# Whole-batch, double-buffered matrix transfers and half-row local products in a chunked state-space recurrence

**Trace summary.** The page is one execution under the profiler, slowest core; times in us unless marked ns, Lnnn a source line. Parts: engine busy times, 40 slices in busy tenths (PEclk is TensorE's granted clock), DMA queues, the critical chain, the costliest instruction groups (busy, mean ns, idle before and its releaser), DMA issues. The chain is left out here.

```text
span 1366.7 us, 32073 instructions
## 1 busy us (share of the span) xinstructions
PE 1083.5 (79%) x7724; PEld 774.9 (57%) x7725; DVE 728.8 (53%) x2733; ACT 470.9 (34%) x1569; POOL 584.0 (43%) x862
## 2 busy tenths in 40 slices
PE   5787878878781298898998999556777777899897
PEld 2444444444440176676776777454566656577775
DVE  4667666666753376656656656403333333455554
ACT  2444444443440032232232232122222222266664
POOL 4656666665657023123123123142222222077776
PEclk9989888998975599999999999778989888899999
DMA  5222222222221544544544544634443444277776
GB/s 166 82 84 81 92 77 83 86 84 85 77 84 54 192 139 155 171 136 155 167 137 149 168 136 156 157 92 114 113 114 104 108 107 110 80 204 209 202 208 172
DMA packets 186391, 173.93 MB, mean 127 GB/s; under 512 B 81670, under 2 KB 156839, under 8 KB 186024
## 3 DMA queue, kind: packets, MB, share of 16 engines
q1 hardware_dynamic: 172296, 133.50, 32.6%
q0 software_dynamic: 12288, 33.57, 8.0%
q10 hardware_dynamic: 1760, 6.30, 1.2%
HBM read 92.54 MB, written 80.74 MB: 127 GB/s over the span
## 5 line engine op out<-in xcount | busy, mean ns | idle before, releaser
L1058 PE MATMUL psYE<-W,XTE 128*128 x576 | 161.7, 404 | 10.0 <-issue 3.6
L456 PE MATMUL psU<-WIN,XT 128*128 128x512 f32 x256 | 157.1, 747 | 0.0
L1441 PE MATMUL psM<-TM,US 128*128 128x160 f32 x512 | 96.7, 341 | 71.4 <-ACT YL L1360 56.1
L1296 POOL COPY US<-U 128x512 f32 (+1 forms) x64 | 67.9, 1066 | 194.0 <-PE psM L1441 193.9
L291 POOL DMA_INDIRECT rows<-XN,posu x128 | 128.1, 1001 | 46.7 <-issue 36.0
L1593 POOL DMA_INDIRECT G<-results,pos x128 | 126.3, 987 | 39.6 <-issue 38.1
L888 POOL TENSOR_TENSOR DT<-XR,own 128x512 f32<-128x512 f32 x80 | 84.5, 1056 | 134.6 <-ACT XR L924 134.6
L1624 PE MATMUL psO<-WO,YT 128*128 128x256 f32 x512 | 125.0, 387 | 13.8 <-DVE O L1687 13.6
L1441 PEld LDWEIGHTS psM<-TM,US 128*128 128x128 f32 x512 | 84.6, 219 | 73.5 <-issue 73.5
L1416 DVE TENSOR_TENSOR U<-psC,YL 128x512 f32 (+1 forms) x64 | 64.0, 1040 | 116.1 <-PE psC L1474 116.1
L1058 PEld LDWEIGHTS psYE<-W,XTE 128*128 128x128 f32 x576 | 100.1, 194 | 41.1 <-issue 30.9
(11 more groups left out here) (196 smaller groups left out, 2211.7 us busy)
## 6 DMA issues: line engine op xcount, KB each, us to landing
XE<-rows SPq DMA_DIRECT2D x144, 128.0 KB, 2.0
results<-YE SPq DMA_DIRECT2D x144, 128.0 KB, 1.9
DL<-stash_d SPq DMA_DIRECT2D x64, 256.0 KB, 2.8
stash_d<-Dsq SPq DMA_DIRECT2D x48, 256.0 KB, 2.1
X<-in_x SPq DMA_DIRECT2D x64, 128.0 KB, 2.1
partial<-acc SPq DMA_DIRECT2D x64, 128.0 KB, 2.2
TM<-responses SPq DMA_DIRECT2D x128, 64.0 KB, 2.8
R<-partial SPq DMA_DIRECT2D x62, 128.0 KB
```

The source lines that it names most:

```text
L456: last = nc.tensor.matmul(psU[q][:], XT[:, q, k, :], WIN[:, k, :], start=(k == 0), stop=(k == KD - 1))
L1058: last = nc.tensor.matmul(psY[q][:], XTE[:, q, k, :], W[:, k, bass.ds(col, D)], start=(k == 0), stop=(k == KD - 1))
L1296: nc.gpsimd.tensor_copy(US[:, j, :, :].rearrange("p i (c b) -> p i c b", b=BATCH), src.rearrange("p (b c) i -> p i c b", b=BATCH)).then_in ...
L1441: last = nc.tensor.matmul(psM[j % 2][:, i // 2, (i % 2) * MW:(i % 2 + 1) * MW], US[:, j, i, :], TM[:, j, i, :], start=True, stop=True, ski ...
```

**Timings so far.**

| what | value |
|---|---|
| time, median of 3 runs | 1380.04 us (1371.11 to 1380.87) |
| the profiled execution: time, span | 1369.47 us, 1366.7 us |
| mean granted TensorE clock in the span | 0.90 |
| PE busy / DVE / ACT / POOL | 1083.5 / 728.8 / 470.9 / 584.0 us |
| 1000 to 1050 us of the span: PE busy, DMA share, granted clock | 41.91 us, 0.42, 0.86 |
| transfers of that stretch, from issue to landing (median): QGR, TM, DL, YB | 2.6, 2.8, 2.7, 2.0 us |

**Reference program.**

```python
x = L0_attn_x                       # (8, 1024, 256)
xn = _layernorm(x, axis=-1)
# recurrent branch, on xn
u = _rmsnorm(xn, norm_w) @ Win + b_in            # 512 channels
u = conv(u, conv_w, 4 taps, causal, per channel) + conv_b
def step(hc, u_t):
    hc = jnp.einsum('bdr,drs->bds', hc, A) + u_t[:, :, None] * Bv[None]
    y = jnp.einsum('bds,ds->bd', hc, Cv)
    return (hc, y)
_, ys = jax.lax.scan(step, h0, u.transpose(1, 0, 2))
recurrent = ys.transpose(1, 0, 2) @ Wout + b_out + xn
# expert branch, on xn: softmax over 16 experts, the best two, two shared experts
return x + recurrent + experts(xn)
```

**Patch.** In the recurrence, TM and DL get two buffers each, and a batch's Toeplitz matrices come in two transfers instead of eight, its scan matrices in one instead of four. They are issued two batches ahead. TM loses its zero blocks: each of a pair's two channels becomes a product of its own, over 64 of the 128 rows, with 80 columns, written to a PSUM bank of its own. The state-input matrices are kept without zeros, at half the size, and `place` is one copy a batch, behind the four copies of PSUM. The output matrices YB are loaded as before, in eight transfers a batch into one buffer. In the prologue, the first outputs move from GpSimd to VectorE and into the first batch, and GpSimd sums the offsets before it gathers the second batch. Smaller parts: two memsets go, and a few semaphores are merged.

```diff
-MW = P + 2 * NST
+MW = T + NST
...
-        QG = sb("QG", [P, 2, GB * CG // 2, 2, NST])
+        QG = sb("QG", [P, 2, GB * PG4, NST])
...
-        TM = sb("TM", [P, GB, PG4, MW])
-        QGR = sb("QGR", [P, 2, GB, PG4, 2 * NST])
+        TM = sb("TM", [P, 2, GB, PG4, MW])
+        QGR = sb("QGR", [P, 2, GB, PG4, NST])
         US = sb("US", [P, GB, PG4, P])
         YL = sb("YL", [P, 2, GB, PG4, P])
         QS = sb("QS", [P, GB, PG4, 2 * NST])
         HX = sb("HX", [P, 2, GB, BATCH + P])
-        DL = sb("DL", [P, SCANS, GB, P])
+        DL = sb("DL", [P, 2, SCANS, GB, P])
+        RT = DL[:, 1, 0, 0:2, :]
         YB = sb("YB", [P, GB, CG, T])
-        RT = sb("RT", [P, 2, P])
-        FT = sb("FT", [P, 2, KI, P])
         KC = sb("KC", [P, KI, 2])
...
-        s_clear = sem("re_toeplitz_then_carry_cleared")
+        s_clear = sem("re_carry_cleared")
+        s_T = sems("re_toeplitz", 2)
+        s_Qs = sems("re_state_input_matrices", 2)
+        s_D = sems("re_scan_matrices", 2)
...
-            def toeplitz(k, j):
+            def toeplitz(k, q):
                 for e in range(2):
-                    sp.dma_start(TM[e * T:(e + 1) * T, j, :, e * T:(e + 1) * T],
-                                 bass.AP(table, k * (GB * CG * P) + j * (CG * P) + e * P,
-                                         [[1, T], [2 * P, PG4], [1, T]])).then_inc(s_T[j], 16)
+                    sp.dma_start(TM[e * T:(e + 1) * T, q, :, :, 0:T].rearrange("p j i c -> p (j i) c"),
+                                 bass.AP(table, k * (GB * CG * P) + e * P, [[1, T], [2 * P, GB * PG4], [1, T]])).then_inc(s_T[q], 16)
             def state_input_matrices(k, q):
                 sp.dma_start(QGR[:, q, :, :, :].rearrange("p j i s -> p (j i s)"),
                              stash_q[at(k), :, :].rearrange("a p c -> p (a c)")).then_inc(s_Qs[q], 16)
-            def scan_matrices(k, l):
-                sp.dma_start(DL[:, l, :, :], stash_d[at(k), l, :, :, :].rearrange("a p j c -> p (a j) c")).then_inc(s_D[l], 16)
+            def scan_matrices(k, q):
+                sp.dma_start(DL[:, q, :, :, :].rearrange("p l j c -> p l (j c)"),
+                             stash_d[at(k), :, :, :, :].rearrange("a l p j c -> p (a l) (j c)")).then_inc(s_D[q], 16)
...
             state_input_matrices(0, 0)
+            toeplitz(0, 0)
+            sp.dma_start(ident[:], t["ident"]).then_inc(s_c, 16)
             state_input_matrices(1, 1)
             for s in range(2):
                 for e in range(2):
                     sp.dma_start(heads[2 * s + e:2 * s + e + 1, :],
                                  U[e * T + s:e * T + s + 1, :, :].rearrange("p n d -> p (n d)")).then_inc(s_heads, 16)
-            sp.wait_ge(s_clear, 1)
-            for j in range(GB):
-                toeplitz(0, j)
-            for l in range(SCANS):
-                scan_matrices(0, l)
+            scan_matrices(0, 0)
             sp.wait_ge(s_clearY, 1)
             output_matrices(0)
+            channel_responses()
             first_inputs()
-            channel_responses()
-            for j in range(GB):
-                wait_apart(sp, s_main, j + 1, s_passed)
-                toeplitz(1, j)
+            toeplitz(1, 1)
             sp.wait_ge(s_rtc, 2)
...
+            scan_matrices(1, 1)
...
             def body(k, q, more, n):
                 if more >= 2:
-                    wait_apart(sp, s_Qc, GB * (k + 1), s_passed)
+                    wait_apart(sp, s_Qc, k + 1, s_passed)
                     state_input_matrices(k + 2, q)
+                    wait_apart(sp, s_main, GB * (k + 1), s_passed)
+                    toeplitz(k + 2, q)
+                    wait_apart(sp, s_lev, SCANS * (k + 1), s_passed)
+                    scan_matrices(k + 2, q)
                 if more >= 1:
-                    for j in range(GB):
-                        wait_apart(sp, s_lev, SCANS * k + j + 1, s_passed)
-                        scan_matrices(k + 1, j)
-                        if more >= 2:
-                            wait_apart(sp, s_main, GB * (k + 1) + j + 1, s_passed)
-                            toeplitz(k + 2, j)
                     wait_apart(sp, s_car, GB * (k + 1), s_passed)
                     output_matrices(k + 1)
...
-            for k in range(2):
-                for j in range(GB):
-                    gather(k, j)
...
-            first_outputs()
+            for j in range(GB):
+                gather(0, j)
+            pool.wait_ge(s_off, 16 * 2 * KI)
+            for l in range(7):
+                a = l % 2
+                nc.gpsimd.tensor_tensor(BT[:, 1 - a, :, 0:KLEN], BT[:, a, :, 0:KLEN], BT[:, a, :, (1 << l):KLEN + (1 << l)],
+                                        ALU.add).then_inc(s_bt, 1)
+                pool.wait_ge(s_bt, l + 1)
+            for j in range(GB):
+                gather(1, j)
...
-            def place(k, q, j, n):
-                if j == 0:
-                    act.wait_ge(s_Qs[q], 16 * n)
-                if not isinstance(k, int) or k > 0:
-                    act.wait_ge(s_main, GB * (k - 1) + j + 1)
-                nc.scalar.activation(TM[:, j, :, P:MW], QGR[:, q, j, :, :], ACT.Copy).then_inc(s_Qc, 1)
+            def place(k, q, loads):
+                act.wait_ge(s_Qs[q], 16 * loads)
+                if not isinstance(k, int) or k > 1:
+                    act.wait_ge(s_main, GB * (k - 1))
+                nc.scalar.activation(TM[:, q, :, :, T:MW].rearrange("p j i s -> p (j i) s"),
+                                     QGR[:, q, :, :, :].rearrange("p j i s -> p (j i) s"), ACT.Copy).then_inc(s_Qc, 1)
             def local(k, q, j):
                 act.wait_ge(s_main, GB * k + j + 1)
                 if not isinstance(k, int) or k > 0:
                     act.wait_ge(s_qT, k)
-                src = psM[j % 2][:, :, 0:2 * MW].rearrange("p a (b c) -> p a b c", c=MW)
-                nc.scalar.activation(QS[:, j, :, :].rearrange("p (a b) s -> p a b s", a=2), src[:, :, :, P:MW], ACT.Copy).then_inc(s_q, 1)
+                src = psM[j % 2][:, :, 0:PG4 * MW].rearrange("p e (i c) -> p e i c", c=MW)
+                nc.scalar.activation(QS[:, j, :, :].rearrange("p i (e s) -> p e i s", e=2), src[:, :, :, T:MW], ACT.Copy).then_inc(s_q, 1)
                 if not isinstance(k, int) or k > 1:
                     act.wait_ge(s_U, GB * (k - 2) + j + 1)
-                nc.scalar.activation(YL[:, q, j, :, :].rearrange("p (a b) c -> p a b c", a=2), src[:, :, :, 0:P],
+                nc.scalar.activation(YL[:, q, j, :, :].rearrange("p i (e c) -> p e i c", e=2), src[:, :, :, 0:T],
                                      ACT.Copy).then_inc(s_YL, 1)
...
-            act.wait_ge(s_c, 16)
-            act.wait_ge(s_clear, 1)
-            for j in range(GB):
-                place(0, 0, j, 1)
+            place(0, 0, 1)
+            place(1, 1, 1)
             for j in range(GB):
                 local(0, 0, j)
-                place(1, 1, j, 1)
             turned(0, 0)
             act.wait_ge(s_rt, 2)
             for w in range(2):
                 nc.scalar.activation(RT[:, w, :], psC[w][:, 0, :], ACT.Copy).then_inc(s_rtc, 1)
-            act.wait_ge(s_rt, 4)
-            for w in range(2):
-                nc.scalar.activation(FT[:, w, :, :], psC[w][:], ACT.Copy).then_inc(s_rtc, 1)
             def body(k, q, more, n):
                 if more >= 1:
                     for j in range(GB):
                         local(k + 1, 1 - q, j)
-                        if more >= 2:
-                            place(k + 2, q, j, n + 1 - q)
+                if more >= 2:
+                    place(k + 2, q, n + 1 - q)
+                if more >= 1:
                     turned(k + 1, 1 - q)
...
-            nc.vector.memset(TM[:], 0.0).then_inc(s_clear, 1)
...
+            def first_outputs():
+                dve.wait_ge(s_bt, 7)
+                dve.wait_ge(s_rt, 4)
+                last = P - BATCH
+                tokens = (slice(0, last), 0), (slice(last, P), T)
+                for j in range(KI):
+                    for part, b in tokens:
+                        op = nc.vector.tensor_scalar(FX[:, 1, j, part], psC[0][:, j, part], KC[:, j, 0:1],
+                                                     BT[:, 1, j, b:b + 1], ALU.mult, ALU.add)
+                op.then_inc(s_fx, 1)
+                for j in range(KI):
+                    for part, b in tokens:
+                        nc.vector.tensor_scalar(FX[:, 0, j, part], psC[0][:, j, part], KC[:, j, 1:2],
+                                                BT[:, 1, j, b + 1:b + 2], ALU.mult, ALU.add)
+                dve.wait_ge(s_fx, 1)
+                for j in range(KI):
+                    op = nc.vector.scalar_tensor_tensor(FX[:, 1, j, :], psC[1][:, j, :], KC[:, j, 1:2], FX[:, 1, j, :],
+                                                        ALU.mult, ALU.add)
+                op.then_inc(s_fx, 1)
             def body(k, q, more, n):
                 for l in range(SCANS):
```

(109 more changed lines are left out.)

**After the run.** The edit saved 4.8% of the run time.

The changed kernel takes 1312.33 us (1305.8 to 1315.02) against 1379.69 us: a ratio of 0.9515, 95% interval 0.9469 to 0.9561, so 67 us less.

The account below looks back on a forecast made before the run. It took TensorE, held up once a batch by the QGR wait, as the bound, then the loop through YB. Fifteen periods at 4 us less make 60 us, prologue about even, gain rounded down to 54: 1326 us, range 1303 to 1374.

Parts of the forecast that it names:

- fifteen periods at 4 us less: Recurrence loop: fifteen batch periods each 4 us shorter make 60 us, rounded down to a gain of 54.
- The step on the wait for QGR: Recurrence loop: TensorE idles 3.92 us before the fourth local product because `place` waits for QGR; the change removes this wait.
- the loop through YB: Recurrence loop, YB's single buffer: issues 6.01 us, landing 2.0, carried products 4.7, plus 0.4 to first issue; about 13.3 us.
- allowance for longer transfers in the same queue: SyncE's queue in the loop: batch time allowed as 14.2 us, instead of about 13.3, for longer transfers sharing it.
- The loop's new period: Recurrence loop after the change: a batch takes about 13.3 us, with 14.2 allowed.
- The half-row products: Local products, 16 matmuls a group instead of 8: near 1.2 us if halves overlap, two chances in three; otherwise 2.0 us.
- The prologue "about even": Prologue before the loop: its time is left about even by the change.

**Why the prediction was right, and where its steps were off.**

**Main cause.** A period runs from one batch's first scan level to the next batch's. The fourteen periods of the loop after the first batch fell from 17.25 to 12.56 us in the mean, 65.7 us in all, because two limits that lay beside each other were lifted at once. One was ScalarE's order: `place`, standing among the copies out of PSUM, waited for a transfer that SyncE issued late, and TensorE waited for those copies 2.7 to 4.2 us in thirteen of the fourteen periods, 47.0 us in all, and then worked at the lower clock for a while. The other was SyncE's queue: 21 issues and the waits between them took 16.0 to 16.9 us of each batch. With only `place` moved in the kernel before, it took 1361.1 us and the loop's period was 16.46 us, as TensorE then waited for the output matrices behind SyncE's queue. With the change made but `place` left among the copies it took 1368.24 us, at 16.84 us a period. The order alone is worth 20 us of the whole time, all of the change but the order 13, both together 67; in the fourteen periods of the profiled executions 11.1, 5.8 and 65.7 us.

**The forecast, 1326 us in a range from 1303 to 1374, faster: right, in part by luck.** 1312.33 us lies inside, and the gain was 67 us where I had put 54. The sum took fifteen periods at 4 us less; measured were fourteen at 4.7. It had taken the period before from two batches as 18.15 us, where the mean is 17.25, and allowed 14.2 us for the new one, which is 12.56: two errors that partly cancel. And it counted on one wait alone. That the same change also cut SyncE's queue from 21 issues a batch to 12, without which most of the gain stays away, was no term of it.

**The step on the wait for QGR: right, but only half the cause.** The prediction held that TensorE's idle time of 3.9 us comes from `place` waiting for QGR, which SyncE issues behind the eight YB transfers, and took the loop through YB (8 issues, landing, carried products) as the limit that is left, with an allowance for longer transfers in the same queue. It did not add up SyncE's whole batch. With the issues of TM and DL in eight and four pieces the queue was nearly as long as the period, so moving `place` alone, which by the prediction's reasoning should have given nearly the whole gain, gave 20 us of the 67.

**The loop's new period: 12.57 us, where I had 13.3 and allowed 14.2.** The carried products and the transposes between them take 4.2 us at full clock (1004.82 to 1009.03), not 4.7, and SyncE's longer transfers cost the path nothing. The YB loop is 0.44 us from the next scan level's start, when the carried products are done, to the first issue, 5.89 us of issues, about 2.0 of landing and 4.2 of products, 12.5 us: as long as TensorE's own work, which fills the period (174.00 us busy of 174). No wait for YB is seen in the loop, so TensorE's own work is what bounds it now; the transfers would allow almost no less.

**The half-row products: the doubt was decided well.** The question was whether two products over different 64 rows overlap in the array; the prediction gave it two chances in three. In turns, 16 matmuls take 1.05 us from the group's start to the next instruction; with the four products of the upper half ahead of the four of the lower, 1.56 us, and the kernel takes 1343.97 us, 32 us more. The trace is in line with the Trainium skill, "TensorE: Matmul & The Clock Gate", Part 3 on packing small matmuls, which says that small matmuls addressed to different tiles of the array run concurrently. It does not prove it, since the order in turns also changes the PSUM bank with every product. But the halves do not make TensorE's work shorter: in the kernel before, the next to last batch, in which TensorE waits for no transfer, ran a period of 11.93 us with full-row products, and the changed kernel's take 12.47 to 12.58. A scan level with its group took 1.98 us there in the mean and takes 2.09 now. The three rows are the scan level that starts that batch, its first carried product, and the next batch's scan level:

```profile
1167.94 1.05 PE L1461 MATMUL psSc<-HX,DL 128*128 128x120 f32 x8
...
1175.86 1.88 PE L1474 MATMUL psC<-YB,HX 128*128 128x512 f32 x4
...
1179.87 1.05 PE L1461 MATMUL psSc<-HX,DL 128*128 128x120 f32 x8
```

What the halves bring is room: at 80 columns instead of 160, two buffers of TM take the memory of one.

**The clock.** Before, the product behind TensorE's wait took up to 2.47 us where the others took 1.26 to 1.28; the mean granted clock of the loop was 0.89. In the changed loop, without idle time, it is 1.00. So the lost wait came back twice. Of the 65.7 us, 47.0 are the waits themselves; the rest, about 19, is TensorE's busy time, 194.6 us in the fourteen periods before and 175.8 after, though a batch's work is no shorter at full clock.

**The prologue "about even": right in the sum.** From the recurrence's first instruction to the first scan level of its second batch it is 61.76 us before (876.56 to 938.32) and 61.57 after (884.61 to 946.18). The parts moved: 12.84 us less up to the first scan level, 12.65 us more in the first period, 41.27 us against 28.62. In that period TensorE waited 12.52 us, as the second batch's Toeplitz matrices were issued behind the offsets and the first inputs and landed last, and GpSimd gathered the second batch only behind the offset sums. So the evenness hid a gain that was left lying: with both steps put back in front the first period was 31.60 us, and the kernel took 1301.61 us.

**What stays open.** Why 16 half-row matmuls one half after the other take 1.56 us, and not the 2.0 that eight matmuls of 64 columns over all rows (1.00 us) would suggest, was not tried. How much of the gain the second buffers have, and how much the smaller number of issues, is not separated. With only `place` moved in the kernel before, SyncE issued the last Toeplitz matrices 9.5 us after their single buffer had come free, which speaks for the issues. Cutting the transfers into pieces again, with the buffers kept, took 1409.67 us, but there the first product also had to wait for all pieces of its batch. Why the recurrence started 8.05 us later in the changed kernel's profile was not tried either.

**What to carry to other kernels.**

Add up one period of each in-order queue, the issuing engine's too, before you call a wait the bottleneck: here a wait of 3.6 us in the mean hid a queue of issues nearly as long as the whole period, and either one taken away alone gave less than a third of what both gave together. Put work that waits for a late transfer behind the copies that free PSUM for TensorE. And measure a prologue over its whole length: the longer first period alone looks like a loss of 12.65 us, but the way up to it was as much shorter. Then read its waits all the same: putting two steps in front took another 10 us off the first period.

**What the runs showed of the hardware that was not expected.**

The time of an issue on SyncE's queue did not go by the bytes that it moved. In the loops it was 0.70 to 0.74 us for a 64 KB Toeplitz transfer (1.39 to 1.47 for two) and 0.74 us for one of 256 KB (1.48 for two), 0.74 us for each 16 KB YB transfer (5.89 for eight), but 0.34 us for a scan matrix of 256 KB and 0.47 us for all four together, 1 MB. What sets it was not tried. So 21 issues took 16.0 to 16.9 us of each batch, with their waits, and 12 took 9.5 (996.90 to 1006.42).
The Trainium skill, "DMA: Bandwidth & Descriptors", section "Issuing engines are not separate DMA queues", calls the time on the sequencer to initiate a DMA usually small relative to the DMA itself. In this trace it is not: it is 0.74 us of issue against 2.0 from issue to landing for YB, and the issues of a batch before, with their waits, were longer than TensorE's work on it (13.9 us busy a period in the mean).
